# Layer 1 attention with sums by GpSimd and maxima copied by VectorE, x loaded ahead of the weights, and a shorter fp8 rounding in the first FFN

### What is the reference?

```python
x = x + L0_xattn(layernorm(x), ctx, ...)
x = x + L0_ffn(layernorm(x), w_fc, w_proj)
x = x + L1_xattn(layernorm(x), ctx, mask, ...)
...
# L0_ffn: per-tensor scale, e4m3 cast, twice
scale_x = maximum(max(abs(x2d)) / 448, 1e-6)
x8 = (x2d / scale_x).astype(float8_e4m3fn)
out = (x8 @ w8.T) * (scale_x * scale_w)
# the second product is fed with
h = square(relu(h))
...
# L1_xattn: 16 heads of 8, 256 targets, 256 sources, 8 batches
q = Wq @ target + bq;  k = Wk @ source + bk;  v = Wv @ source + bv
dot = q.T @ k / sqrt(8)
dot = mask * dot - (1 - mask) * 1e6
amap = softmax(dot, axis=-1) * mask
out = amap @ v
```

### What does the change do?

In the first sublayer the loads of wo, wfc and wproj (and what is queued behind them) wait until x and the context have landed. In the first FFN VectorE takes only maxima of the ReLU outputs, ScalarE squares while it scales, the positive numbers are rounded by three operations in place of four, and the value bias is no longer added by a second product per value tile. In layer 1 attention GpSimd adds the two source halves of the exponentials, so that one group of ones products serves two steps; VectorE takes each block of turned maxima out of PSUM in one copy, which ScalarE then casts; ScalarE adds the value bias to each batch's output; and the probes' lead grows from 8 steps to 12 over the first 16 steps.

```diff
+FP8_STEP = 2.0 ** 20
+FP8_LEAST = FP8_MIN_NORMAL * (1.0 + 2.0 ** -6)
+
+
+def positive_to_fp8_grid(nc, steps, v, least, out):
+
+    steps.mark(nc.vector.tensor_scalar(least, v, FP8_LEAST, None, ALU.max))
+    steps.settle()
+    steps.mark(nc.vector.scalar_tensor_tensor(out=v, in0=least, scalar=FP8_STEP, in1=v, op0=ALU.mult, op1=ALU.subtract))
+    steps.settle()
+    return nc.vector.scalar_tensor_tensor(out=out, in0=least, scalar=FP8_STEP, in1=v, op0=ALU.mult, op1=ALU.subtract)
 
 
 def to_fp8_grid(nc, steps, v, magic, out):
...
@@ -195,6 +207,8 @@
                 sp.dma_start(T.CTX[:, 4 * g:4 * g + 4, :],
                              T.dram["ctx"][4 * g:4 * g + 4].rearrange("b p d -> p b d")).then_inc(ctx_in, 16)
             sp.dma_start(T.Wh[:, :, :], T.dram["Wh"].rearrange("h d e -> d h e")).then_inc(wh_in, 16)
+            sp.wait_ge(x_in, 32)
+            sp.wait_ge(ctx_in, 32)
             sp.dma_start(T.wo[:, :, :], T.dram["wo"].rearrange("(c p) n -> p c n", c=DC)).then_inc(wo_in, 16)
             sp.dma_start(T.wfc[:, :, :], T.dram["wfcT"].rearrange("(c p) n -> p c n", c=DC)).then_inc(T.wfc_in, 16)
...
@@ -447,8 +460,7 @@
 
                 for n in range(first, first + 8):
                     at = PS[:, 6 + n % 8 // 4, (n % 4) * P:(n % 4 + 1) * P]
-                    nc.tensor.matmul(at, T.CTX[:, n // PC, (n % PC) * P:(n % PC + 1) * P], WV, start=True, stop=False)
-                    t = nc.tensor.matmul(at, T.ones[0:1, :], BVROW[0:1, :], start=False, stop=True)
+                    t = nc.tensor.matmul(at, T.CTX[:, n // PC, (n % PC) * P:(n % PC + 1) * P], WV, start=True, stop=True)
                     if n % 4 == 3:
                         t.then_inc(value_mm, 1)
 
...
@@ -476,7 +488,10 @@
                                          X8T[:, c, (k % 2) * HALF:(k % 2 + 1) * HALF], start=(c == 0), stop=(c == DC - 1))
                 t.then_inc(fc_mm, 1)
             pe.wait_ge(value_ready, B * PC)
-            spread_max(nc, pe, T, F, 2, 3, 1, 7, 6, amax_ready, amax_turned, scale_ready, scale_spread)
+            pe.wait_ge(amax_ready, 2)
+            nc.tensor.transpose(PS[0:1, 7, 0:P], F.amax[:, 3:4], T.ident[:, :]).then_inc(amax_turned, 1)
+            pe.wait_ge(scale_ready, 2)
+            nc.tensor.matmul(PS[:, 6, 0:2], T.ones[0:1, :], F.square_row, start=True, stop=True).then_inc(scale_spread, 1)
             pe.wait_ge(r_ready, 2 * L0_FC)
             keys(2)
             keys(3)
...
@@ -526,8 +541,7 @@
                                      scale=F.deq[:, 0:1]).then_inc(r_ready, 1)
             act.wait_ge(inv_ready, 2)
             for f in range(L0_FC):
-                act.wait_ge(h_ready, f + 1)
-                nc.scalar.activation(H[:, f, :], H[:, f, :], ACT.Copy, scale=F.inv[:, 3:4]).then_inc(v_ready, 1)
+                nc.scalar.activation(H[:, f, :], H[:, f, :], ACT.Square, scale=F.square[:, 1:2]).then_inc(v_ready, 1)
                 if f in (1, 2):
                     keys(f + 1)
...
@@ -549,16 +563,27 @@
             for f in range(L0_FC):
                 dve.wait_ge(r_ready, 2 * f + 2)
                 steps.mark(nc.vector.tensor_reduce(F.SC[:, 24 + f:25 + f], H[:, f, :], AX.X, ALU.max))
-                steps.settle()
-                nc.vector.tensor_tensor(H[:, f, :], H[:, f, :], H[:, f, :], ALU.mult).then_inc(h_ready, 1)
+            steps.settle()
             nc.vector.tensor_reduce(F.amax[:, 3:4], F.SC[:, 24:24 + L0_FC], AX.X, ALU.max).then_inc(amax_ready, 1)
-            make_scales(nc, dve, steps, T, F, 2, 3, 1, 7, 6, amax_turned, scale_ready, scale_spread, inv_ready)
-            steps.mark(nc.vector.tensor_tensor(F.deq[:, 1:2], F.scale[:, 1:2], F.scale[:, 3:4], ALU.mult))
+            dve.wait_ge(amax_turned, 2)
+            steps.mark(nc.vector.tensor_reduce(F.top[:, 3:4], PS[0:1, 7, 0:P], AX.X, ALU.max))
+            steps.settle()
+            steps.mark(nc.vector.tensor_tensor(F.square_row[:, 0:1], F.top[:, 3:4], F.top[:, 3:4], ALU.mult))
+            steps.mark(nc.vector.tensor_scalar(F.square_row[:, 1:2], F.top[:, 3:4], FP8_MAX ** -0.5, 1e-3, ALU.mult, ALU.max))
+            steps.settle()
+            steps.mark(nc.vector.tensor_scalar(F.square_row[:, 0:1], F.square_row[:, 0:1], 1.0 / FP8_MAX, 1e-6, ALU.mult, ALU.max))
+            steps.mark(nc.vector.reciprocal(F.square_row[:, 1:2], F.square_row[:, 1:2]))
+            steps.settle()
+            nc.vector.tensor_copy(F.top[:, 3:4], F.square_row[:, 0:1]).then_inc(scale_ready, 1)
+            dve.wait_ge(scale_spread, 2)
+            nc.vector.tensor_copy(F.square, PS[:, 6, 0:2]).then_inc(inv_ready, 1)
+            dve.wait_ge(inv_ready, 2)
+            steps.mark(nc.vector.tensor_tensor(F.deq[:, 1:2], F.scale[:, 1:2], F.square[:, 0:1], ALU.mult))
             for f in range(L0_FC):
                 dve.wait_ge(v_ready, f + 1)
                 if f:
                     dve.wait_ge(h8_ready, f)
-                to_fp8_grid(nc, steps, H[:, f, :], magics[:, f % 2, :], H8[:, f, :]).then_inc(h8_ready, 1)
+                positive_to_fp8_grid(nc, steps, H[:, f, :], magics[:, f % 2, :], H8[:, f, :]).then_inc(h8_ready, 1)
             for k in range(4):
                 dve.wait_ge(proj_mm, k + 1)
...
@@ -637,8 +663,12 @@
     MK = HH * PC
     RING = HH + 1
     STEPS_H = STEPS_B // 2
-    LEAD = STEPS_H + 4
+    PROBE_STEPS = B * STEPS_B + 1
     LAG = 2
+
+    def probed(n):
+
+        return min(PROBE_STEPS, n + 1 + STEPS_H + 4 + min(n // 4, 4)) if n >= 0 else STEPS_H + 4
     SCALE = float(L1_HD) ** -0.5
 
...
@@ -706,7 +736,7 @@
             def max_parts(k):
 
                 r = k % 4
-                pool.wait_ge(max_copied, 2 * k + 2)
+                pool.wait_ge(max_first, k + 1)
                 nc.gpsimd.tensor_tensor(MT[0:MK, r, :], MT[0:MK, r, :], MTP[0:MK, r, 0, :], ALU.subtract).then_inc(max_left, 1)
                 pool.wait_ge(max_left, 2 * k + 1)
                 nc.gpsimd.tensor_copy(MTP[0:MK, r, 1, :], MT[0:MK, r, :]).then_inc(max_left, 1)
@@ -715,17 +745,31 @@
 
             def close(b):
 
-                pool.wait_ge(den_read, 2 * b + 2)
+                pool.wait_ge(biased, b + 1)
                 nc.gpsimd.tensor_tensor(ATT[:, b % 2, :], ATT[:, b % 2, :], MASKB[:, b, :], ALU.mult).then_inc(att_ready, 1)
                 pool.wait_ge(att_ready, b + 1)
                 nc.gpsimd.tensor_tensor(X[:, b, :], X[:, b, :], ATT[:, b % 2, :], ALU.add).then_inc(x_done, 1)
 
-            for k in range(2 * B):
-                max_parts(k)
-                if k == 4:
+            def add_chunks(q):
+
+                pool.wait_ge(exp_ready, PC * q + PC)
+                if q >= 2:
+                    pool.wait_ge(den_mm, q - 1)
+                first = PC * q % 4
+                nc.gpsimd.tensor_tensor(ES[:, q % 2, :, :], E[:, first, :, :], E[:, first + 1, :, :], ALU.add).then_inc(sum_ready, 1)
+
+            max_parts(0)
+            turned = 1
+            for n in range(B * STEPS_B):
+                if n % PC == 1:
+                    add_chunks(n // PC)
+                while turned < 2 * B and STEPS_H * (turned + 1) < probed(n):
+                    max_parts(turned)
+                    turned += 1
+                if n == STEPS_B:
                     pool.wait_ge(maskb_in, 16)
-                if k >= 4 and k % 2 == 0:
-                    close(k // 2 - 2)
+                if n % STEPS_B == 0 and n > STEPS_B:
+                    close(n // STEPS_B - 2)
             close(B - 2)
             close(B - 1)
             pool.wait_ge(x_done, B)
...
@@ -742,7 +786,7 @@
                 if n >= 0:
                     half, k = n // RING, n % RING
                     if k == HH:
-                        pe.wait_ge(max_copied, 2 * half + 2)
+                        pe.wait_ge(max_copied, half + 1)
                     else:
                         pe.wait_ge(probe_read, HH * half + k + 1)
...
@@ -789,13 +833,21 @@
                     pe.wait_ge(ones_set, GROUPS)
                 if i == 0 and b >= 2:
                     pe.wait_ge(den_read, 2 * (b - 1))
-                for half, tile in ((0, VZ[b * PC + c]), (1, OZ)):
-                    for j in range(4):
-                        t = nc.tensor.matmul(PS[32 * j:32 * j + 32, 6 + b % 2, half * POS:(half + 1) * POS],
-                                             tile[:, g * P + 32 * j:g * P + 32 * j + 32], E[:, n % 4, j, :],
-                                             start=(i == 0 and half == 0),
-                                             stop=(i == STEPS_B - 1 and half == 1))
+                for j in range(4):
+                    t = nc.tensor.matmul(PS[32 * j:32 * j + 32, 6 + b % 2, 0:POS],
+                                         VZ[b * PC + c][:, g * P + 32 * j:g * P + 32 * j + 32], E[:, n % 4, j, :],
+                                         start=(i == 0), stop=False)
                 t.then_inc(pv_mm, 1)
+
+            def denominator(q):
+
+                b, g = q // GROUPS, q % GROUPS
+                pe.wait_ge(sum_ready, q + 1)
```

(102 more changed lines are left out.)

### What does the profiler show before the change?

One profiled execution on the slowest core, in us unless ns is written; L12 is line 12 of the kernel. 1 busy time (PEld: TensorE's weight loads), 2 busy tenths in 40 slices (PEclk: granted clock), 3 DMA queues, 4 the chain that ended last, 5 costly groups with the idle time before them and its releaser, 6 DMA issues. The chain is left out here.

```text
span 1026.4 us, 15248 instructions
## 1 busy us (share of the span) xinstructions
PE 833.5 (81%) x5926; PEld 573.8 (56%) x5926; DVE 491.2 (48%) x1022; ACT 300.7 (29%) x487; POOL 121.2 (12%) x159
## 2 busy tenths in 40 slices
PE   4948753788889849899699899999996976598993
PEld 3634421244445437666588566676685554485772
DVE  2696388366766444834422222222215589542324
ACT  2322540334444513555111111121212332112420
POOL 0000000011221210100041000000050200150014
PEclk9976665779999968999699999999998989598997
DMA  8003030532422010000894011111020100622323
GB/s 299 26 2 99 0 93 4 156 89 56 87 50 50 2 52 1 1 3 3 298 396 174 11 41 36 36 36 37 23 85 22 47 2 2 208 77 83 109 77 107
DMA packets 61530, 76.54 MB, mean 75 GB/s; under 512 B 8612, under 2 KB 54933, under 8 KB 60181
## 3 DMA queue, kind: packets, MB, share of 16 engines
q1 hardware_dynamic: 56357, 65.41, 20.5%
q0 software_dynamic: 3072, 8.39, 2.5%
q10 hardware_dynamic: 2032, 1.77, 0.5%
HBM read 54.58 MB, written 20.58 MB: 73 GB/s over the span
## 5 line engine op out<-in xcount | busy, mean ns | idle before, releaser
L1564 PE MATMUL PS<-arena,XN 128*128 x368 | 136.0, 513 | 1.1 <-ACT XN L1636 1.1
L856 DVE TENSOR_REDUCE arena<-PS 128x2 f32<-128x512 f32 x128 | 84.0, 687 | 59.4 <-PE PS L756 59.2
L1516 PE MATMUL PS<-XNT,arena 128*128 128x256 f32 x448 | 105.3, 394 | 0.9 <-ACT CTX L1642 0.9
L1564 PEld LDWEIGHTS PS<-arena,XN 128*128 128x128 f32 x368 | 67.3, 193 | 52.5 <-issue 46.8
L1516 PEld LDWEIGHTS PS<-XNT,arena 128*128 128x128 f32 x448 | 88.4, 199 | 14.5 <-ACT CTX L1642 1.8
L1774 DVE TENSOR_TENSOR CTX<-CTX,PS 128x640 f32<-128x640 f32 (+1 forms) x46 | 26.7, 580 | 131.8 <-ACT CTX L1650 131.8
L838 ACT ACTIVATE arena<-PS 128x1024 f32<-128x1024 f32 x64 | 65.6, 1024 | 78.6 <-PE PS L778 78.6
L1583 PE MATMUL PS<-arena,XN 128*128 x322 | 77.4, 380 | 1.6 <-DVE XN L1778 1.6
L1738 DVE TENSOR_TENSOR arena<-CTX,PS 128x256 f32<-128x256 f32 x56 | 23.6, 421 | 100.2 <-ACT CTX L1630 100.1
L794 PE MATMUL PS<-arena 128*32 128x256 f32 x1024 | 69.0, 389 | 0.0
L1493 POOL DMA_INDIRECT arena<-slot_results,arena x32 | 30.8, 961 | 285.4 <-DMA slot_results<-CTX 276.3
(11 more groups left out here) (271 smaller groups left out, 1262.2 us busy)
## 6 DMA issues: line engine op xcount, KB each, us to landing
arena<-in_l2f_gate_up SPq DMA_DIRECT2D x10, 1280.0 KB, 15.8
arena<-in_l2f_down SPq DMA_DIRECT2D x10, 640.0 KB, 14.6
CTX<-slot_rows SPq DMA_DIRECT2D x46, 128.0 KB, 2.0
scr_k<-arena SPq DMA_DIRECT2D x24, 192.0 KB, 2.4
arena<-scr_k SPq DMA_DIRECT2D x8, 576.0 KB
arena<-scr_q SPq DMA_DIRECT2D x24, 192.0 KB
arena<-in_l3f_gate_up SPq DMA_DIRECT2D x10, 352.0 KB, 4.8
slot_results<-CTX SPq DMA_DIRECT2D x24, 128.0 KB, 1.7
```

Of the source, the lines that this page charges most:

```text
L856: nc.vector.tensor_reduce(MX[:, b, PC * k:PC * k + PC], PS[:, (RING * (2 * b + k // HH) + k % HH) % 2, :].rearrange("p (c s) -> p c s", c=PC),
L1516: t = nc.tensor.matmul(PS[:, n % 4, half * QUARTER:(half + 1) * QUARTER], WSGU[p // 4][:, c, half * cols + starts[k]:half * cols + starts[ ...
L1564: i = nc.tensor.matmul(GU[:, lo:hi], ROWST[:, t % 2, c, :], WGU[:, bass.ds(expert[t], 1), c, lo:hi], start=(c == 0), stop=(c == DC - 1))
```

### What were the times without the change?

| What | Value |
|---|---|
| time, median of 3 | 1032.08 us (1027.05 to 1032.82) |
| time of the profiled execution, its span | 1028.24 us, 1026.4 us |
| busy: TensorE, VectorE, ScalarE, GpSimd | 81%, 48%, 29%, 12% |
| DMA in 5 to 27 us from the start | 340 to 418 GB/s |
| VectorE has the FFN's first fp8 activations ready | 98.1 us from the start |
| rounding of one 128 x 1024 tile in the first FFN (VectorE, four operations) | 0.69, 0.69, 1.23, 1.22 us; from tile to tile 4.04 us |
| first FFN, its last VectorE work | ends 176.7 us |
| attention step of layer 1 in steady state; batch of 8 | 1.98 us; 18.6 us |
| VectorE's two probe reductions in a step | 1.29 us |
| reciprocal and product for half a batch's outputs | 0.95 and 0.29 us |
| GpSimd, 128 x 256 add of two fp32 tiles | 0.72 to 0.73 us |
| layer 1 attention, its last GpSimd work | ends 360.9 us |

### Faster or slower?

The edit saved 3.0% of the run time.

The kernel takes 995.99 us, the median of four runs (993.63 to 1008.42), against 1032.4 us for four runs of the kernel before. The ratio is 0.9696, with a 95% interval of 0.9657 to 0.9736. The four runs of the change lie 15 us apart, and their spans go with their mean granted TensorE clock: 991.8 us at 0.890, 992.5 and 995.9 us at 0.888, 1006.6 us at 0.877. The forecast was 984 us.

What follows compares the result with a forecast made beforehand. In three stretches the engine that ends last is relieved, TensorE pacing layer 1 attention: 3.5 (start) + 24.7 (first FFN) + 22 (attention) = 50 us, 2 kept for late maxima, giving 984 us, range 968 to 1001.

Steps and rivals of the forecast that it cites:

- late maxima: Whole forecast: 2 us kept back from the summed gain because the chain of the maxima grows by an engine.
- TensorE's 16 bias products, ahead of the turned fp8 activations, held up the up-projection: First FFN: sixteen bias products of 0.72 us fall away on TensorE before the up-projection, minus 11 us.
- VectorE takes only maxima: First FFN: without squares VectorE reaches the joint maximum near 128.4 us in place of 137.06, minus 8.7 us.
- One rounding operation less: First FFN: rounding loses one of four operations, 4.04 to 3.4 us per tile, eight times, minus 5 us.
- The start: First sublayer: with weights held back x lands near 12 us, so VectorE's statistics begin earlier than 15.65 us, minus 3.5 us.
- Layer 1 attention: Layer 1 attention: TensorE paces it; fewer denominator products and shorter waits, less stalls and bias step, net minus 22 us.
- half of the ones products: Layer 1 attention: half of the weighing products are denominators, and only half of those remain, minus 17 us.
- TensorE's waits on ScalarE's copies of the maxima: Layer 1 attention: TensorE waits 14.8 us for these copies; one short VectorE copy instead saves 10 us.
- stalls: Layer 1 attention: VectorE needs some 13.4 us per batch, near TensorE's new 15.2, so stalls give back about 4 us.
- the bias step: Layer 1 attention: adding the value bias to the output adds 1 us.
- The strongest way to end slower: Layer 1 attention: GpSimd's add takes about 4.7 us, pacing batches at 22.8 us; kernel ends at 1037 us; slower 0.02.
- A theory of load alone: Experiments' theory A: TensorE's lighter load keeps its clock low in layer 1 attention; 1031 us with half the ones products.

### Why was the prediction right in the first FFN and wrong in layer 1 attention?

**The main cause of the gain is the first FFN.** The kernel with start and FFN changed and the old layer 1 attention has the whole ratio, 0.9696 against 0.9696 of the full change. In the traces the FFN fell from 102.1 to 73.2 us, 28.9 us against 24.7 forecast. The forecast was 48 us less in all (50, with 2 kept for late maxima); the medians gave 36 less, the profiled spans 34.6. The measured 995.99 us lies in the forecast range of 968 to 1001, but that is partly luck: the attention missed its term by 19 us, and 5.8 us that the first two stages gave beyond theirs made up for some of it.

- *TensorE's 16 bias products, ahead of the turned fp8 activations, held up the up-projection (forecast: minus 11).* Right in mechanism, low in size: the up-projection starts 14.2 us earlier in the stage. The term was sized by the 16 products alone at 0.72 us; but without them TensorE's clock also stayed at 2.4 GHz through the value tiles, so that the 16 that remain take 2.05 us per eight. With the second products put back into the changed kernel it took 1013.94 us, and the stage 90.0 us in place of 73.2. There the row of a value product rises from 0.49 to 0.80 us within the run of them, which is 2.4 and 1.2 GHz.
- *VectorE takes only maxima (minus 8.7).* The joint maximum comes 13.2 us after the up-projection's start, where it came 21.8 us after: minus 8.6.
- *One rounding operation less (minus 5).* From the joint maximum to the next sublayer 34.7 us in place of 40.8: minus 6.1; the tile takes 3.32 us in place of 4.04, and the two fused operations cost 1.23 us each, no more than the simple two-input ones before. One tile after the change:

```profile
116.14 0.69 DVE L116 TENSOR_SCALAR arena<-arena 128x1024 f32<-128x1024 f32 x1
116.87 1.23 DVE L118 SCALAR_TENSOR_TENSOR arena<-arena 128x1024 f32<-128x1024 f32 x1
118.13 1.23 DVE L120 SCALAR_TENSOR_TENSOR arena<-arena 128x1024 bf16<-128x1024 f32 x1
```

**The start (x loaded ahead of the weights, forecast minus 3.5) is right for the load, not for the time.** VectorE begins at 12.84 us in place of 15.65, 2.8 us earlier. The first sublayer ended 5.1 us earlier in the profiled run; in five other kernels with the same start it took 70.8, 72.2, 74.4, 75.3 and 75.4 us, against 75.8 before, although VectorE began on x at 12.7 to 13.1 us in each. What differs is the clock. The changed kernel, and then the kernel with all ones products made by TensorE, in the same two stretches:

```profile
18.00:26.00 8.00, 7.84 (x51) 5.78 (x50) 4.88 (x12) 3.18 (x6) 0.54 (x2) 1.00 1.06 360
38.00:42.00 4.00, 4.00 (x20) 3.54 (x19) 3.90 (x4) 1.20 (x2) 0.00 (x0) 1.00 0.00 0
```

```profile
18.00:26.00 8.00, 7.04 (x40) 5.87 (x41) 3.99 (x10) 2.39 (x4) 0.71 (x2) 0.79 1.05 336
38.00:42.00 4.00, 4.00 (x13) 3.25 (x13) 3.90 (x4) 0.82 (x2) 0.00 (x0) 0.67 0.00 0
```

From 16 to 50 us the mean granted clock was 1.00 in the two kernels that took 70.7 and 70.8 us, 0.95 in those with 72.2 and 74.4, and 0.90 in those with 75.3 and 75.4. In the kernel before, and in a copy of it in which only the attention was edited, it was 0.90 too, and they took 75.8 and 75.6 us. So at the same clock in that stretch the first sublayer ended 0.2 to 0.5 us earlier with the new load order (from 50 to 76 us the clock was lower with it, 0.67 against 0.80), and 4.6 of the 5.1 us are missing in the two new kernels that had it at 0.90. That the stage's number came near is in part luck. Why the clock fell in some executions and not in others is open.

**Layer 1 attention (net minus 22) is the step that failed: minus 2.8.** The forecast took 17 us for half of the ones products and 10 for TensorE's waits on ScalarE's copies of the maxima, gave back 4 for stalls and 1 for the bias step, and let all eight batches have it. The steady loop came as forecast: 16.0 us per batch in place of 18.6, 2.6 us less where 2.9 had been put. The start and the end of the stage had been priced like the middle, and they are not:

- Batches 1 to 3 took 65.7 us in place of 57.0, 8.7 more, though each has half the ones products (four extra probe steps are added to TensorE in them). TensorE stayed at 1.2 GHz for 33 us after the first scores (8 to 9 before), busy nearly throughout.
- The lead that grows from 8 to 12 steps made this worse. It pulls four probe steps into the first 17 steps. With the lead held at 8 steps, everything else unchanged, the clock was low for 16 us, the first three batches took 51.8 us, the attention 171.9 in place of 181.3, and the kernel 987.72 us. Steps 7 to 11 alone took 9.1 us in place of 17.3; in one kernel the clock was up there, in the other not. Those 8.2 us are the low clock and one extra probe step; two other extra probe steps lengthened their steps by 1.4 us and, at 2.4 GHz, by 1.1, which leaves an estimated 7 us for the clock. The other 5.7 us of the 13.9 are not taken apart: probe work, waits and a second stretch of about 3 us at 1.2 GHz near 230 us lie in them. Later batches return 4.5 of the 13.9.
- Fewer products made it worse too, in company with that lead. With TensorE's own ones products back in the first two batches the clock was low for 12 to 13 us, and the kernel, with more work, took 986.45 us. With them in all eight batches, and the growing lead kept, it was low for 8 us.
- At the end, without probes, TensorE runs ahead of GpSimd. The last adds stand back to back, and the last ones products wait for them. GpSimd and TensorE at the end of the changed kernel's attention:

```profile
309.25 9.33 POOL L759 TENSOR_TENSOR arena<-arena 128x1024 f32<-128x1024 f32 x4
...
318.63 0.64 PE L847 MATMUL PS<-arena 128*32 128x256 f32 x8 [1.52 <-POOL arena L759]
```

  From the last scores to the next sublayer it takes 11.2 us in place of 8.6. The forecast had put 1 us for the bias step and nothing for this queue. It had estimated an add at 2.05 us; it takes 2.35. Of the 2.6 us, 2.0 lie between the last scores and VectorE's first reciprocal (5.4 us in place of 3.4), TensorE's wait of 1.5 for the last add among them, and 0.6 are the bias step. The strongest way to end slower, GpSimd pacing every batch, was not borne out: 12.9 busy us in 16. That is near the 13.3 forecast, but by two errors that cancel: the adds were put too low by 1.2 us per batch, and GpSimd's other work, 3.5 us, had been put at 5.1 (its own case of slow adds, 22.8 us per batch with adds of 4.7, left 4.0 for it). Late maxima, for which 2 us were kept, show as 2.5 us of waiting by TensorE, 1.5 for VectorE's copies and 1.0 for the rows' DMA.

Summed: 8.7 more in batches 1 to 3, 0.5 more before the first scores, 2.6 more at the end, against 7.7 less in batches 4 to 6, 5.0 in the seventh and 1.8 in the last steps.

What stays open is why the low clock lasts as long as it does. It lasted 8 to 9 us before and 33 in the change. Taking half of the ones products from the kernel before gave 11 us low and 9 mixed; the growing lead with all ones products on TensorE gave 8; the halved ones products with a fixed lead, in the changed kernel, gave 16. Neither alone explains 33 us. And part of it is not the attention's code at all: the same attention, run after an FFN that was 16.8 us longer, was low for 26 us, and took 178.1 us in place of 181.3. Each of these lengths is that of one profiled execution; only the times of two kernels, four runs each, stand behind the order: with the fixed lead, and with TensorE's ones products in two batches, the kernel was faster than the change beyond the intervals. A theory of load alone forecast 1031 us for the kernel before with half its ones products; it took 1017.83.

The page "TensorE: Matmul & The Clock Gate" of the Trainium skill, Part 1, says that the low clock is the default state and that activity releases it, at a point that varies from run to run. The traces agree that the point varies: 26 and 33 us after the first scores in two executions of the same attention code. They do not show that activity alone decides it, since TensorE was busy for 31.4 of the first 32 us and was not released in them. The page adds that for modelling the ramp costs under 1% of a typical kernel; here the estimated 7 us are 0.7% of the kernel, but nearly a third of the 22 us that the forecast expected of the attention.

### What carries over to other kernels?

A steady loop that gets lighter on TensorE must be priced with its ramp: read the granted clock from the first product of the stage, and do not multiply the steady saving by the number of batches. A prefetch that deepens in the first steps of a stage adds its work where the engine is still at its low clock, and here it went with a longer low clock; a fixed lead gave the same steady batch and 9 us less. Before looking at the large loop, look for small products standing in the queue ahead of what everybody waits for: 16 of them were worth half of the gain.

### What did the runs show of the hardware?

- TensorE, busy 31.4 of 32 us, stayed at 1.2 GHz for all of them; the same attention code after a longer FFN was at 2.4 GHz after 26 us, and other arrangements of nearly the same products after 8 to 16 us.
- Adding products made the kernel faster: 986.45 us with TensorE's ones products in two batches, 995.99 without them (ratios 0.9578 and 0.9696, whose intervals do not meet).
- The add of two 128 x 1024 fp32 tiles took 2.35 us on GpSimd; a two-input operation of that shape on VectorE took 1.23 us. The GPSIMD Engine Reference of the Trainium skill, section 4.1, gives about twice VectorE's time for two inputs; the trace agrees, with 1.9. The adds did not slow VectorE's PSUM reductions, 0.685 us each in place of 0.687.
- The same start code took 70.7 to 75.4 us in six kernels, with VectorE beginning on x within 0.4 us of the same time; the mean granted clock from 16 to 50 us was 1.00 in the shortest and 0.90 in the longest.
